# Linear attention and a mixture of experts on one core: scores in passes of 64 keys for two heads, three units a batch, with three engines' queues reordered

## The chip, the core and the metric

The kernel runs on one core of a Trainium2 chip. The metric is the device time of one execution in microseconds (us). Before the change it was 268.1 us, the median of three runs (267.86 to 268.83). The work is done by TensorE (PE; its weight loads stand apart as PEld), VectorE (DVE), ScalarE (ACT), GpSimd (POOL) and the queue of SyncE (SP), which issues transfers. Each takes its instructions in the order in which they are written, and semaphores tie them together.

## The reference

16 batches of 256 tokens with 128 features pass one layer; everything is float32. Cut to what matters:

```python
xn = layernorm(x)
q, k, v = xn @ Wq, xn @ Wk, xn @ Wv          # 16 heads; q and k have 16 features, v has 8
A = (q . k) ** 2 / 16, kept where key <= query
o = (A @ v) / (A.sum(-1) + 1e-5)             # the chunked scan of the reference gives this
x = x + o @ Wo
y = layernorm(x)
logits = y @ gate_w + gate_b                  # 8 experts; softmax, the two best scores
h = relu((y * w_i) @ w1[i] + b1[i]); y_i = h @ w2[i] + b2[i]
x = x + y_i of the chosen expert with the highest number
```

## The kernel before, in words

**Periods.** A list of periods p runs over the batches; in period p each step works on its own batch: `new` = p (projections), `core` = p - 1 (scores), `late` = p - 2 (end of weighing, division), `tail` = p - 3 (output projection, residual, second norm), and for pairs of batches the logits (4 behind), the choice of the expert (5 behind, in odd p) and the scatter of the rows to memory sorted by expert (6 behind). Five blocks, one an engine, write out their order by hand.

**Attention.** Queries and keys lie with their features over the partitions: a strip of 32 partitions holds two heads. `k_sb` exists twice, with every second head's 16 features zeroed (`part_k`, L432 on ScalarE and L686 on VectorE), so one strip gives one head's scores. `score_group` (L1085) takes one of four groups (4 strips, one parity): per strip a matmul of 128 keys by 256 queries and one of the second 128 keys by 128 queries, into four banks of PSUM called `sc`. `square` (L410) squares all 1536 columns into `scores[g]` with ScalarE, `mask` (L560) zeroes keys after the query with GpSimd's affine_select on 1024 of them, and `weigh` (L1106) multiplies with the values, 32 output partitions a strip, into the bank `av`; a column of ones in `v_ext` gives the denominators. The next score group waits for the square (`after(pe, squared, GROUPS * b + g)`, L1096), since `sc` is there once. `spread` (L709) turns `av` into SBUF, `divide` (L715) divides there and transposes again to `oT`, `project_o` (L1160) applies Wo.

**Norms and routing.** `norm1_stats` and `norm1_apply` (L648, L659) are VectorE's, the root is a power on GpSimd (L566). After `residual` (L730) and `norm2_stats` (L737) of a pair, GpSimd takes the root (L575), VectorE computes logits and ranks (`route_logits`, L757, to `route_best`), ScalarE the exponent (L418), VectorE the choice, TensorE counts tokens (`prefix`, L1172), and `scatter` (L583) sends the rows. In period NB VectorE first makes a table of the expert tiles; SP reads it and loads weights and rows. Then 39 tiles of 128 rows pass the experts (from L1264 on).

**Order on ScalarE** in a period: square 0, exponent of the choice's pair, copy_q, square 1, square 2, part_k, place_v, square 3, copy_xnT. **On GpSimd**: mask 0, a first norm's root, mask 1, a second norm's root, mask 2, scatter, mask 3. **In the first period** (L1213) TensorE also does half a weighing of batch 0.

## Time and profile before

| what | value |
|---|---|
| median of three runs | 268.1 us |
| the profiled execution, its span | 267.88 us, 266.1 us |
| granted TensorE clock | 0.998 of full |
| busy share PE, DVE, ACT, POOL | 93, 74, 64, 62% |
| score groups of batch 1 and of batch 15 begin | 18.78 and 163.97 us |
| first matmul of the experts | 179.46 us |
| VectorE: gap, ahead, rank | 0.42 us each |
| VectorE: spread, and from it to the end of divide | 0.70, 2.55 us |
| VectorE: the first table, whole | 3.0 us |

The span runs from the first to the last instruction; the time also holds what lies around it. A row of the timeline gives start, duration, engine, line, what is written from what, and in brackets the idle time before it with the engine that ended it. L1080 is the helper that issues every matmul, so matmuls are told apart by what they write. Rows of one kind that touch are merged.

### The profile page before, as it was taken

Reading aid. Unit: us, or ns where it says so; the run is one execution under the profiler, and the core shown is the slowest. Engines: PE = TensorE matmul, PEld = TensorE weight load, DVE = VectorE, ACT = ScalarE, POOL = GpSimd, SP = SyncE. Lnnn points to the kernel's source line nnn. Section 1 sums busy time; section 2 is a strip of 40 time slices with the busy share of each in tenths; the row PEclk is TensorE's granted clock in tenths of the full one; section 3 lists DMA queues with packets and bytes.
Section 4 is the critical chain, followed back from the end, with each engine's and each line's share of the span. In section 5 each row is a group of like instructions: output and inputs, shape, how many; then the busy total and the mean of one; then the engine's idle time right before and its main releaser. Section 6 shows DMA issues by size and latency. Waiting matters only on the chain.

```text
span 266.1 us, 9039 instructions
## 1 busy us (share of the span) xinstructions
PE 246.9 (93%) x3072; PEld 198.6 (75%) x3072; DVE 198.0 (74%) x715; ACT 169.0 (64%) x311; POOL 165.8 (62%) x190
## 2 busy tenths in 40 slices
PE   6998999999999999999999998887999999999993
PEld 2676777777776776777677766545989999999992
DVE  4777466786899899899799798659888655555552
ACT  2687776776867777677767767534555665656640
POOL 6265555555876976878766766850577774545455
PEclk9999999999999999999999999999999999999999
DMA  3689999999940000000000000446666489767410
GB/s 86 169 277 320 363 357 361 355 358 351 360 132 23 17 6 24 10 14 23 2 23 21 2 23 20 136 129 177 189 178 183 136 256 277 201 185 200 107 39 10
DMA packets 31692, 40.58 MB, mean 153 GB/s; under 512 B 3442, under 2 KB 24468, under 8 KB 31648
## 3 DMA queue, kind: packets, MB, share of 16 engines
q1 hardware_dynamic: 29376, 35.76, 43.9%
q0 software_dynamic: 2272, 4.25, 4.6%
q8 instruction: 26, 0.43, 0.7%
q14 instruction: 18, 0.15, 0.2%
HBM read 17.98 MB, written 22.48 MB: 152 GB/s over the span
## 4 chain that ended last, share of the span: by engine, by line
PE 66%; ACT 17%; DVE 7%; POOL 5%; issue 4%; DVEq 1%; POOLq 0%
PE sc L1080 33%; PE p L1080 22%; ACT scores L413 16%; PE av L1080 8%; PE p L1083 3%; POOL expert_rows L591 2%; POOL scores L563 2%; DVE hT L1008 1%; POOL out L604 1%; DVE logit L764 0%; DVE y_sb L1014 0%; DVE scaled L762 0%; DVE y_sb L1020 0%; POOL rstd L580 0%; DVEq L302 0%
## 5 line engine op out<-in xcount | busy, mean ns | idle before, releaser
L413 ACT ACTIVATE scores<-sc 128x1536 f32<-128x1536 f32 x64 | 92.8, 1451 | 44.8 <-PE sc L1080 44.5
L563 POOL TENSOR_SCALAR_AFFINE_SELECT scores<-scores 128x1024 f32<-128x1024 f32 x64 | 71.1, 1113 | 45.4 <-ACT scores L413 44.6
L1080 PE MATMUL sc<-q_sb,k_sb 32*128 32x256 f32 (+1 forms) x1024 | 59.9, 347 | 9.2 <-ACT scores L413 4.9
L1080 PEld LDWEIGHTS sc<-q_sb,k_sb 32*128 32x128 f32 x1024 | 47.8, 184 | 26.5 <-issue 16.6
L604 POOL DMA_INDIRECT out<-y_sb,xr x39 | 38.5, 987 | 26.1 <-DVE y_sb L1020 21.9
L1080 PE MATMUL av<-scores,v_ext 128*32 128x256 f32 (+1 forms) x1024 | 48.8, 329 | 0.3 <-POOL scores L563 0.2
L513 ACT ACTIVATE hT<-sc,b_sb 128x128 f32<-128x128 f32 x78 | 24.4, 363 | 32.9 <-PE sc L1080 32.9
L1080 PE MATMUL sc<-xwT,w_t 128*128 128x128 f32 x312 | 41.6, 276 | 0.0
L1080 PEld LDWEIGHTS av<-scores,v_ext 128*32 128x32 f32 x1024 | 29.0, 110 | 15.8 <-POOL scores L563 1.0
L1008 DVE TENSOR_SCALAR hT<-sc,b_sb 128x128 f32<-128x128 f32 x78 | 23.8, 346 | 20.8 <-PE sc L1080 18.2
L591 POOL DMA_INDIRECT expert_rows<-rows,slot_i x32 | 32.7, 1023 | 9.9 <-issue 7.6
L1080 PEld LDWEIGHTS sc<-xwT,w_t 128*128 128x128 f32 x312 | 37.9, 192 | 0.1
L1080 PE MATMUL av<-w_sb,hT 128*128 x160 | 22.4, 283 | 0.0
L1080 PE MATMUL p<-w_sb,hT 128*128 x152 | 20.6, 279 | 0.0
L1080 PEld LDWEIGHTS av<-w_sb,hT 128*128 128x128 f32 x160 | 19.4, 191 | 1.3 <-issue 0.2
L506 ACT ACTIVATE xw<-xr 128x128 f32<-128x128 f32 x39 | 19.8, 510 | 0.6 <-issue 0.6
L1080 PEld LDWEIGHTS p<-w_sb,hT 128*128 128x128 f32 x152 | 18.4, 192 | 0.5 <-issue 0.2
L1080 PE MATMUL p<-xnT,wk_sb 128*128 128x256 f32 x62 | 17.6, 406 | 0.6 <-ACT xnT L425 0.6
L663 DVE TENSOR_SCALAR xn<-rows,mv,rstd 128x128 f32<-128x128 f32 x32 | 16.1, 545 | 2.4 <-POOL rstd L572 2.2
L712 DVE STREAM_TRANSPOSE u_sb<-av 128x512 f32<-128x512 f32 x16 | 11.4, 713 | 7.6 <-PE av L1080 7.5
L1080 PE MATMUL p<-xnT,wq_sb 128*128 128x256 f32 x62 | 16.2, 383 | 0.0
L690 DVE TENSOR_SCALAR k_sb<-p,parity 128x512 f32<-128x512 f32 x15 | 11.1, 737 | 5.8 <-ACT k_sb L436 5.8
(147 smaller groups left out, 333.9 us busy)
## 6 DMA issues: line engine op xcount, KB each, us to landing
expert_rows<-pad_rows SPq DMA_DIRECT2D x11, 1572.0 KB, 18.0
w_t<-in_L_ffn_w SPq DMA_DIRECT2D x39, 256.0 KB, 3.5
xr<-expert_rows SPq DMA_DIRECT2D x39, 65.5 KB, 2.4
rows<-in_L_attn_hidden_states SPq DMA_DIRECT2D x16, 128.0 KB, 2.7
out<-y_sb,xr POOLq DMA_INDIRECT x39, 3.2
b_sb<-in_L_ffn_b SPq DMA_DIRECT2D x1, 512.0 KB, 4.4
expert_rows<-rows,slot_i POOLq DMA_INDIRECT x32, 2.5
wk_sb<-in_L_attn_Wk SPq DMA_DIRECT2D x1, 128.0 KB, 2.5
```

The costliest lines, as they stand in the source:

```text
L413: nc.scalar.activation(scores[g][:, :, :, :].rearrange("p c a t -> p c (a t)"), sc[:, :, 0:SW], ACT.Square, scale=Q_SCALE).then_inc(square ...
L506: nc.scalar.activation(xw[t % 2][:, :], xr[t % XR][:, 0:D], ACT.Identity, bias=xr[t % XR][:, MEAN:MEAN + 1], scale=xr[t % XR][:, FACTOR:FA ...
L513: ins = nc.scalar.activation(hT[t % HT][:, c * P:(c + 1) * P], up_bank[t % 2][0][:, c * P:(c + 1) * P], ACT.Relu, bias=b1_sb[:, bass.ds(e ...
L563: nc.gpsimd.affine_select(out=scores[g][:, :, 0:2, :], in_=scores[g][:, :, 0:2, :], compare_op=ALU.is_ge, fill=0.0, base=0, pattern=[[0, G ...
L591: nc.gpsimd.indirect_dma_start(out=region, out_offset=bass.IndirectOffsetOnAxis(ap=slot_i[:, b, j:j + 1], axis=0), in_=rows[:, b, j, :], i ...
L604: nc.gpsimd.indirect_dma_start(out=out.rearrange("b l d -> (b l) d"), out_offset=bass.IndirectOffsetOnAxis(ap=xr[t % XR][:, IDCOL:IDCOL + ...
L663: ins = nc.vector.tensor_scalar(xn[b % 2][:, j, :], rows[:, b, j, 0:D], mv1[:, b, j, 0:1], rstd1[:, b, j:j + 1], ALU.subtract, ALU.mult)
L690: nc.vector.tensor_scalar(k_sb[b % 2][1][:, :], p5[:, :], parity[:, 1:2], None, ALU.mult).then_inc(k_ready[1], 1)
L712: nc.vector.transpose(u_sb[:, :, :, :, :].rearrange("p n g r w -> p g n (r w)"), av[:, :].rearrange("p (g n w) -> p g n w", g=NG, w=STRIP) ...
L1008: ins = nc.vector.tensor_scalar(hT[t % HT][:, c * P:(c + 1) * P], up_bank[t % 2][1][:, at:at + P], b1_sb[:, bass.ds(e * FC + c, 1)], 0.0, ...
L1080: return nc.tensor.matmul(o, lhsT=l, rhs=r, start=start, stop=stop)
L1083: return nc.tensor.transpose(o, i, ident[:, :])
```

## The change

64 keys of two neighbouring heads go in one pass. `k_sb` holds, for each 64 keys, one head's keys with the other's features zeroed and then the reverse: 128 columns that give 64 keys of both heads. Tokens are laid out rotated by 64 on the host, so that keys of chunk c meet an unbroken stretch of queries: 256, 192, 128 or 64. The pieces are grouped in three units a batch of 448, 384 and 448 columns a strip. Only the diagonal blocks are masked, by GpSimd's multiplication with a 0/1 tile, 768, 512 and 768 elements a partition. Values are projected in eight pieces, two parities to two halves of the partitions. The score buffers of units 0 and 1 are doubled; a batch is weighed as one block, one period after its scores. `spread` writes to PSUM, and `divide` reads it there. From batch 4 on x is normalised by ScalarE with a scale and a shift that VectorE makes for pairs. The order of all five queues changes, the scatter goes out one period earlier (`SEND` = 5), and Wo comes with one transfer (its rows and Wv's columns are rearranged on the host). The experts' part stays, but for the bank of one block of idle matmuls. The core of the diff (for the units, `score_group` becomes `score`):

```diff
+    GH = P // STRIP
+    CH = P // 2
+    NK = L // CH
+    PLACE = [(c - 1) % NK for c in range(NK)]
+    MEETS = [(0, L), (0, L - CH), (CH, L - CH), (2 * CH, L - CH)]
+    UNITS = [[(0, 0), (0, 3), (0, 2)], [(0, 1), (1, 1)], [(1, 0), (1, 3), (1, 2)]]
+    NU = len(UNITS)
+    WIDTH = [sum(MEETS[c][1] - MEETS[c][0] for _, c in unit) for unit in UNITS]
...
+        k_sb = [sb(f"k_sb{i}", [P, NG, NK, 2, CH]) for i in range(2)]
+        v_ext = [sb(f"v_ext{i}", [P, NK, H // 2, STRIP]) for i in range(2)]
+        scores = [[sb(f"scores{u}{i}", [P, GH, WIDTH[u]]) for i in range(2 if u < 2 else 1)] for u in range(NU)]
...
+        values = p5[:, 0:NK * VW].rearrange("p (c d) -> p c d", c=NK)
+        projected = [bank[:, 0:NTK * DE].rearrange("p (j d) -> p j d", j=NTK) for bank in (av, p5)]
+        u_ps = p7[:, :].rearrange("p (n g r w) -> p n g r w", n=L // STRIP, g=NG, r=2)
+        def output_bank(b):
+            return projected[0 if b < NB - TAIL else 1]
+        def counted(k):
+            bank, at = (p6, 0) if k < EARLY else (p7, NTK * DE)
+            return bank[:, at:at + (PT + 1) * E]
...
+            def square(b, u):
+                act.wait_ge(scored, NU * b + u + 1)
+                after(act, av_done, b - 1 if u < 2 else b)
+                nc.scalar.activation(unit(b, u)[:, :, :], sc[:, :, 0:WIDTH[u]], ACT.Square,
+                                     scale=Q_SCALE).then_inc(squared, 1)
...
+            def normalise_x(b):
+                act.wait_ge(x_scaled, b // PAIR - 1)
+                act.wait_ge(tn_done, b - 1)
+                for j in range(NTK):
+                    ins = nc.scalar.activation(xn[b % 2][:, j, :], rows[:, b, j, 0:D], ACT.Identity,
+                                               bias=shift1[:, b, j:j + 1], scale=rstd1[:, b, j:j + 1])
+                ins.then_inc(xn_ready, 1)
...
                 square(core, 0)
-                if choice is not None:
-                    exponent(choice)
+                if nxt is not None:
+                    copy_xnT(nxt)
                 if new is not None:
-                    copy_q(new)
+                    part_k(new)
                 square(core, 1)
+                if p + 2 < NB:
+                    normalise_x(p + 2)
+                if logits is not None and p < NB:
+                    exponent(logits)
                 square(core, 2)
                 if new is not None:
-                    part_k(new)
                     place_v(new)
-                square(core, 3)
                 if nxt is not None:
-                    copy_xnT(nxt)
+                    copy_q(nxt)
                 if p == NB:
...
+            def mask(b, u):
+                pool.wait_ge(squared, NU * b + u + 1)
+                if b == 0 and u == 0:
+                    pool.wait_ge(dve_const, 3)
+                own = diagonal(b, u)
+                nc.gpsimd.tensor_tensor(own, own, not_after(own), ALU.mult).then_inc(masked, 1)
...
+                if logits is not None and p < NB:
+                    norm2_root(logits)
+                if roots1 is not None and roots1 > 2:
+                    norm1_root(ln1_count(PAIR * roots1), slice(PAIR * roots1, PAIR * roots1 + PAIR))
+                mask(core, 0)
                 if p == NB:
-                    scatter(send + 1)
+                    norm2_root(logits)
                 if p == 1:
                     norm1_root(ln1_count(PAIR), slice(PAIR, 2 * PAIR))
-                if roots1 is not None and roots1 > 2:
-                    norm1_root(ln1_count(PAIR * roots1), slice(PAIR * roots1, PAIR * roots1 + PAIR))
-                if core is not None:
-                    mask(core, 1)
-                if logits is not None:
-                    norm2_root(logits)
-                if core is not None:
-                    mask(core, 2)
+                mask(core, 1)
                 if roots1 == 2:
                     norm1_root(ln1_count(2 * PAIR), slice(2 * PAIR, 3 * PAIR))
                 if send is not None and p < NB:
                     scatter(send)
-                if core is not None:
-                    mask(core, 3)
+                mask(core, 2)
...
+            nc.gpsimd.memset(triangle[:, :], 1.0)
...
+            def norm1_scales(b):
+                dve.wait_ge(ln1_rstd, ln1_count(b))
+                at = slice(b, b + PAIR)
+                nc.vector.scalar_tensor_tensor(out=shift1[:, at, :], in0=mv1[:, at, :, 0], scalar=-1.0, in1=rstd1[:, at, :],
+                                               op0=ALU.mult, op1=ALU.mult).then_inc(x_scaled, 1)
+                nc.vector.tensor_tensor(std1[:, at, :], ve1[:, at, :], rstd1[:, at, :], ALU.mult)
...
+                if p == 1:
+                    norm1_apply(2)
+                    part_k(1)
+                    norm1_apply(3)
+                    norm1_stats((4, 5), ln1_count(4))
+                    continue
+                if core is None or core < 1:
+                    continue
+                gate_x(core)
+                if choice is not None:
+                    route_sum(choice)
+                    route_score(choice)
+                    route_onehot(choice)
+                if pair_of(p, -2) is not None:
+                    norm1_scales(p + 2)
+                if stats is not None:
                     norm1_stats((PAIR * stats, PAIR * stats + 1), ln1_count(PAIR * stats))
                 if tail is not None:
                     residual(tail)
                     norm2_stats(tail)
+                if p == NB:
+                    first_counts(first)
+                    tiles_before(first)
+                    tiles_passed(first)
+                    tiles_packed(first)
+                    table_done(first, 0, tile_row)
+                if new is not None:
+                    part_k(new)
                 if choice is not None:
-                    route_sum(choice)
-                    route_score(choice)
-                    route_onehot(choice)
-                if nxt is not None and nxt > 1:
-                    norm1_apply(nxt)
-                if p == 1:
-                    norm1_stats((4, 5), ln1_count(4))
+                    route_place(choice)
+                    route_taken(choice)
+                    route_rows(choice)
+                if logits is not None and p < NB:
+                    if logits == 0:
+                        dve.wait_ge(bias_in, 16)
+                    route_logits(logits)
+                    route_ahead(logits)
+                    route_best(logits)
                 if late is not None:
                     spread(late)
                     divide(late)
...
+                for g, c, lo, hi, at in pieces(u):
+                    for n in range(GH):
+                        strip = slice(STRIP * n, STRIP * (n + 1))
+                        last = mm(sc[:, n, at], k_sb[b % 2][strip, g, PLACE[c], :, :].rearrange("p r t -> p (r t)"),
+                                  q_sb[b % 2][strip, g * L + lo:g * L + hi])
...
+            def weigh(b):
+                pe.wait_ge(v_ready, b + 1)
+                after(pe, u_ready, b)
+                after(pe, x2_ready, min(b, NB - TAIL))
+                def weigh_piece(u, g, c, lo, hi, at):
+                    for n in range(GH):
+                        ins = mm(av[STRIP * n:STRIP * (n + 1), g * L + lo:g * L + hi],
+                                 v_ext[b % 2][:, PLACE[c], GH * g + n, :], unit(b, u)[:, n, at], start=c == 0, stop=c == 1)
+                    return ins
+                both = list(pieces(1))
+                pe.wait_ge(masked, NU * b + 1)
+                for piece in pieces(0):
+                    weigh_piece(0, *piece)
+                pe.wait_ge(masked, NU * b + 2)
+                weigh_piece(1, *both[0])
+                pe.wait_ge(masked, NU * b + 3)
+                for piece in pieces(2):
+                    weigh_piece(2, *piece)
+                weigh_piece(1, *both[1]).then_inc(av_done, 1)
...
+                for c in range(NK):
+                    for r in range(2):
+                        last = mm(values[CH * r:CH * (r + 1), c, :], xnT[b % 2][:, c * CH:(c + 1) * CH], wv_sb[:, r, :])
...
+                score(0, 0)
                 turn_output()
                 project_half(first_k[1], wk_sb, 1, k_done)
                 gate_output()
                 project_half(first_q[1], wq_sb, 1, q_done)
                 transpose_xn(1)
-                score_group(0, 1)
+                score(0, 1)
                 project_q(1)
                 project_v(0)
-                score_group(0, 2)
+                score(0, 2)
+                transpose_xn(2)
                 project_k(1)
                 project_v(1)
-                score_group(0, 3)
-                weigh(0, 0)
-                weigh(0, 1)
-                transpose_xn(2)
+                project_q(2)
...
+                score(core, 0)
                 if tail is not None:
                     project_o(tail)
-                if new is not None and new > 0:
-                    project_q(new)
-                score_group(core, 1)
-                if late is not None:
-                    weigh(late, 2)
-                    weigh(late, 3)
-                score_group(core, 2)
-                if new is not None and new > 0:
+                if nxt is not None:
+                    transpose_xn(nxt)
+                if new is not None:
                     project_k(new)
+                if p == NB:
+                    weigh(late)
+                score(core, 1)
                 if choice is not None:
                     prefix(choice)
-                if new is not None and new > 0:
+                if p < NB:
+                    weigh(late)
+                score(core, 2)
+                if new is not None:
                     project_v(new)
-                if nxt is not None and nxt > 0:
-                    transpose_xn(nxt)
-                if p == NB:
-
-                    stay_busy(5, p5[:, :])
-                score_group(core, 3)
-                weigh(core, 0)
-                weigh(core, 1)
+                if nxt is not None:
+                    project_q(nxt)
```

## Rows read from the trace of the kernel before

**Rows 1.** the page, part 1: busy time, share of the span and instructions of each engine

```profile
PE 246.9 (93%) x3072; PEld 198.6 (75%) x3072; DVE 198.0 (74%) x715; ACT 169.0 (64%) x311; POOL 165.8 (62%) x190
```

**Rows 2.** timeline, window 98 to 122 us: start, us, engine, line, operation, [idle before]

```profile
101.83 0.94 PE L1080 MATMUL sc<-q_sb,k_sb 32*128 32x256 f32 x16 [0.22 <-ACT scores L413]
...
102.69 0.73 PE L1080 MATMUL p<-wo_sb,oT 128*128 128x136 f32 x4
102.82 1.45 ACT L413 ACTIVATE scores<-sc 128x1536 f32<-128x1536 f32 x1 [0.87 <-PE sc L1080]
...
104.41 0.94 PE L1080 MATMUL sc<-q_sb,k_sb 32*128 32x256 f32 x16
...
105.28 1.51 PE L1080 MATMUL av<-scores,v_ext 128*32 128x256 f32 x32
...
112.12 0.94 PE L1080 MATMUL sc<-q_sb,k_sb 32*128 32x256 f32 x16 [0.23 <-ACT scores L413]
```

**Rows 3.** timeline, window 0 to 30 us

```profile
2.02 0.29 POOL L550 TENSOR_SCALAR_AFFINE_SELECT before<-before 128x128 bf16<-128x128 bf16 x1
...
18.78 0.94 PE L1080 MATMUL sc<-q_sb,k_sb 32*128 32x256 f32 x16
```

**Rows 4.** timeline, window 155 to 200 us, the hand-over to the experts

```profile
163.97 0.94 PE L1080 MATMUL sc<-q_sb,k_sb 32*128 32x256 f32 x16 [0.23 <-ACT scores L413]
...
166.55 0.14 DVE L921 CAST expert_i<-p 1x3 int32<-1x3 f32 x1
...
169.14 2.44 SPq L359 DMA_DIRECT2D w_t<-in_L_ffn_w  x4
...
175.10 2.36 SPq L364 DMA_DIRECT2D xr<-expert_rows  x4
...
179.46 1.12 PE L1080 MATMUL sc<-xwT,w_t 128*128 128x128 f32 x8
```

**Rows 5.** the chain that ended last: start us, us, what

```profile
199.14 0.89 PE sc L1080 x8
```

**Rows 6.** the page, part 5: costliest groups, xcount, busy us, mean ns, idle before

```profile
L413 ACT ACTIVATE scores<-sc 128x1536 f32<-128x1536 f32 x64 | 92.8, 1451 | 44.8 <-PE sc L1080 44.5
L563 POOL TENSOR_SCALAR_AFFINE_SELECT scores<-scores 128x1024 f32<-128x1024 f32 x64 | 71.1, 1113 | 45.4 <-ACT scores L413 44.6
```

**Rows 7.** groups by line and shape of the whole span

```profile
L506 ACT ACTIVATE xw<-xr 128x128 f32<-128x128 f32 x39 | 19.8, 510 | 0.6 <-issue 0.6
...
L425 ACT COPY xnT<-p 128x256 f32<-128x256 f32 x16 | 5.9, 368 | 1.9 <-PE p L1083 1.9
```

**Rows 8.** timeline, windows 98 to 122 and 155 to 200 us: statistics, root, masks, logits

```profile
103.90 0.86 DVE L651 BATCH_NORM_STATS2 stats<-rows 128x6 f32<-128x128 f32 x4
...
105.10 0.39 DVE L732 TENSOR_TENSOR rows<-p,rows 128x256 f32<-128x256 f32 x1
...
105.61 0.48 DVE L740 BATCH_NORM_STATS2 stats<-rows 128x6 f32<-128x128 f32 x2
106.13 0.25 DVE L744 BATCH_NORM_AGGREGATE rows<-stats 128x2 f32<-128x6 f32 x2
...
108.31 1.04 POOL L580 TENSOR_TENSOR rstd<-ve,minus_half 128x4 f32<-128x4 f32 x1
108.49 0.42 DVE L723 TENSOR_TENSOR o_sb<-u_sb,rden 128x256 f32<-128x256 f32 x1
...
110.72 0.22 DVE L762 TENSOR_TENSOR scaled<-raw,rstd 128x32 f32<-128x32 f32 x1
...
173.28 1.04 POOL L580 TENSOR_TENSOR rstd<-ve,minus_half 128x4 f32<-128x4 f32 x1
...
174.30 2.16 POOL L563 TENSOR_SCALAR_AFFINE_SELECT scores<-scores 128x1024 f32<-128x1024 f32 x2
174.35 1.09 DVE L762 TENSOR_TENSOR scaled<-raw,rstd 128x32 f32<-128x32 f32 x1 [2.13 <-POOL rstd L580]
...
175.48 1.03 DVE L764 TENSOR_TENSOR logit<-scaled,gb_sb 128x32 f32<-128x32 f32 x1
```

More of the change, by code:

```diff
@@ L49, in attention_moe_kernel @@
     DE = D + E
+    VW = D // 2 + E
     ROWW = D + 3
@@ L988, in _ @@
                     first_left(first)
-                if new is not None and new > 0:
-                    part_k(new)
-                    gate_x(new)
-                if choice is not None:
-                    route_place(choice)
-                    route_taken(choice)
-                    route_rows(choice)
-                if logits is not None:
-                    if logits == 0:
-                        dve.wait_ge(bias_in, 16)
                     route_logits(logits)
@@ L1083, in transpose, with pieces, score @@
                 return nc.tensor.transpose(o, i, ident[:, :])
-            def score_group(b, g):
-                if b == 0 and g == 0:
+            def pieces(u):
+                at = 0
+                for g, c in UNITS[u]:
+                    lo, hi = MEETS[c]
+                    yield g, c, lo, hi, slice(at, at + hi - lo)
+                    at += hi - lo
+            def score(b, u):
+                if b == 0 and u == 0:
                     pe.wait_ge(half_q_ready, 1)
-                if b == 0 and g < 2:
-                    pe.wait_ge(half_k_ready[g], 1)
-                if g == (2 if b == 0 else 0):
+                    pe.wait_ge(half_k_ready[0], 1)
+                    pe.wait_ge(half_k_ready[1], 1)
+                if u == (1 if b == 0 else 0):
@@ L1104, in score_group @@
[L1104 to L1119 removed]
+                    pe.wait_ge(k_ready[0], b + 1)
@@ L1148, in project_v @@
             def project_v(b):
-                after(pe, x2_ready, b - 2)
-                after(pe, raw_ready, b)
+                if b == 0:
+                    pe.wait_ge(half_k_ready[1], 1)
+                else:
+                    pe.wait_ge(k_ready[1], b + 1)
                 if b == 0:
@@ L1155, in project_v @@
                     pe.wait_ge(wv_in, 16)
-                for j in range(NTK):
-                    last = mm(projected[:, j, :], xnT[b % 2][:, j * P:(j + 1) * P], wv_sb[:, :])
+                for c in range(NK):
+                    for r in range(2):
+                        last = mm(values[CH * r:CH * (r + 1), c, :], xnT[b % 2][:, c * CH:(c + 1) * CH], wv_sb[:, r, :])
                 last.then_inc(v_done, 1)
```

203 lines of the change are left out of this document (93 added, 110 removed).

## The prediction, made before the changed kernel was run

> **What bounds the kernel now.** I read the engine table first, then the costliest groups, then the timeline of two steady periods, then first period and hand-over. TensorE is busy 93% of the span, no other engine over 74% [rows 1]: that looks like a matmul bound, and for the experts' part (from 179.46 on) it is. The attention part has another limit. Its timeline shows one score group of four (0.94 us), the projections of o and q started at 102.69 in the same window as the square at 102.82 (1.45), and the next score group at 104.41, 0.14 after that square ended at 104.27; the same at 112.12 [rows 2]. `sc` is one buffer: scores, square, next scores run in series, and TensorE's other work fits into the square. One turn is 104.41 - 101.83 = 2.58; four make the period, 112.12 - 101.83 = 10.29. Over the 14 periods from batch 1's first score group (18.78) to batch 15's (163.97) it is 10.37 [rows 3, 4], the count matmuls of every other period included. So a period shrinks with fewer or shorter turns, and grows with whatever ScalarE must wait for between two squares.
>
> **Matmuls.** Columns fall from 6144 to 5120 per batch on both sides, the matmuls stay 32. Eight 128-column expert records take 0.89 us in a run of them [rows 5], 0.11 each; a 256-column one costs twice that, 0.216. Four strips run side by side, each matmul as two records: an old group is 2 x 0.216 + 2 x 0.11 = 0.65 and 0.21 of switching, which is the 0.86 between 101.83 and 102.69 [rows 2]. Units 0 and 2 (256, 64, 128 columns): between 0.97 and 1.08, as the 64-column ones take 0.055 or are held at 0.11 by the next weights; I take 1.08. Unit 1 (2 x 192): 0.86. Weighing becomes one block: 2 x 2 x (0.216 + 0.055 + 0.11 + 0.162) + 0.2 = 2.4, against 2 x 1.51 [rows 2]. The value projection becomes 8 small matmuls: 0.5 if its halves run side by side as the strips do, 1.0 if not; I take 0.5, and a switch of 0.2.
>
> **ScalarE.** 1536 elements cost 1.45 us [rows 6]. From the 256-element copy at 0.368 [rows 7] that is 0.85 ns an element, so 1792 cost 1.67. A batch pays 1.67 + 1.45 + 1.67 = 4.79 instead of 5.80. Added: normalising x, 2 x 0.51 by the experts' row; placing v becomes two copies of 256 elements, 0.7, where it was two of 128 [rows 7]. ScalarE stands at some 8.2 us a period, below any period found here.
>
> **The new period, times from its first score.** A turn is the scores to the last record, 0.33 until the square starts, the square, 0.14. Unit 0: square 1.27 to 2.94 (it also waits for copy_q), next scores 3.08; TensorE's o, transposes and k fit (2.8). The copy of xnT (0.37) and k's half (512 elements, 0.6 to 0.7) end at 4.0, square 1 runs 4.05 to 5.53. TensorE: unit 1 until 3.9, weighing until 6.3: here it is the bound. Unit 2: square 7.5 to 9.17, next period 9.3; v and q (1.9 after 7.4) fit. So 9.3 us, and 9.7 with a count (0.25 of work, 0.2 of switching), where nothing else comes late.
>
> **What comes late.** In even periods exponent(logits) now stands in ScalarE's queue between square 1 and square 2, in the same period as its inputs; the old kernel read it a period later. Its chain: VectorE does gate_x when v is placed (until 0.95), the scales (two SBUF inputs; the last mask of the period before still runs, 1.65), std (1.85), two batches' statistics (1.2 to the residual's start at 105.10), residual and its logits, statistics of the tail batch (0.39 + 0.16 + 0.8): 4.6. GpSimd's root, its addition and the power of 1.04: 1.35, so 5.95 [rows 8]. Undisturbed, four VectorE steps of 0.2 end at 6.95 and the exponent at 7.2, before 7.5: free by 0.3 us. But GpSimd has mask 0 and mask 1 right behind the root, both squares long done, and VectorE's `scaled` and `logit` have two SBUF inputs. The old trace shows this configuration once: root until 174.32, two masks 174.30 to 176.46, `scaled` 1.09 and `logit` 1.03 us, each ending with a mask; undisturbed `scaled` took 0.22 [rows 8].
>
> The trace has no multiplied mask. Bounds: affine_select took 0.29 for 128 elements [rows 3] and 1.11 for 1024 [rows 6], so 0.92 ns an element and 0.17; 768 and 512 elements cost 0.88 and 0.64 at one read an element, 1.58 and 1.11 if the second operand is read as dearly. I take the upper, since two tensors are read. `scaled` ends at 7.55, `logit` at 8.7, `shifted` at 9.2, the exponent at 9.45, square 2 at 11.15, period 11.3. The last two even periods (12 and 14) have no two-batch statistics: 10.1. VectorE then owes gap, ahead, rank and best (1.6), spread (0.7) and divide with its transpose (1.6), so oT comes at 13.1, 1.8 into the next period instead of by 1.1: the odd period is 9.7 + 0.65 = 10.35. There the delay may also push onehot into mask 0 (3.0 to 4.7), with residual and weighing behind it: 11.2 at worst.
>
> The Trainium skill (GPSIMD Engine Reference, Elementwise side-by-side cycle accounting) gives about 2.6 cycles an element for a two-input op, 4497 ns for 2048; an estimate from it is 1.7 and 1.2 us, and the even period would be 11.5. The skill (SBUF — State Buffer, SBUF: two separate sides) also says that the loser "fully blocks" for a whole instruction. The masks' rows agree; the root's row does not, since `o_sb` ran 0.42 beside a 1.04 us power [rows 8].
>
> **First period.** GpSimd gets a memset, a select of 0.29 [rows 3] and two more iotas ahead of the first root, 0.7 in all; unit 0 waits for both halves of k (+0.5): first scores at 9.5, over 1 us later. Unit 1 needs the second half of k, which ScalarE makes only behind the longer square and a copy: 13.9. Unit 2 at 16.7; project_k until 18.7; then project_v(1) waits for part_k(1), which stands behind square 2 (until 19.55) and the copy of xnT on ScalarE and then on VectorE: 21.45. With q behind it batch 1's scores start at 23.3, not 18.78: +4.5. The old first period did half a weighing (1.5) that is now done in the next one, inside the 9.3.
>
> **Hand-over.** From batch 15's first scores to the first expert matmul it was 15.5: the table (3.0 of VectorE) ready at 2.7, weights issued from 5.2, rows from 11.1, held by the last scatters [rows 4]. The scatter is a period earlier, but the table is now made behind residual and statistics, at 6.2; with 2.5 until the queue has read it and 2.4 for the weights, rows go out at 11.1 again. So 15.5 stays; oT of the last batch comes 0.6 earlier. The experts' part is as before. Fewer SP transfers at the start and the values out of p7 are hidden.
>
> **Sum.** 23.3 + periods 2 and 3 at 9.2 and 9.3 + 4 x 11.3 + 2 x 10.1 + 6 x 10.35 = 169.3, against 163.97: +5.3; -0.6; span 266.1 + 4.7 = 270.8. The profiled execution took 267.88, 1.8 outside its span and 0.2 under the median of 268.1: 272.6, say 273.
>
> **Rivals.**
> (1) No collision: a multiplied mask does not hold VectorE, or the logits slip ahead of it. For it: the root beside `o_sb`. Against: the masks' rows. Then 23.3 + 18.5 + 6 x 9.3 + 6 x 9.7 = 155.8: -8.2 - 0.6, 259.
> (2) Masks at the lower bound: exponent at 8.2, even periods 10.05 and 9.3, odd 10.2: 161.8, so 265.
> (3) The late logits run through in full: odd periods 11.2, 278. It decides once onehot falls into mask 0. It is the slow side's far end; GpSimd's load (masks 4.3, scatters 2.5, a root 1.35) leaves it no slack either.
> (4) The change doesn't shorten TensorE's work: short pieces wait for weights and v's halves run in turn. Some 0.5 us a period where TensorE is the bound, so (1) becomes 266 to 268 and the forecast hardly moves, since ScalarE sets it.
>
> **Chances.** Forecast 0.43, (3) 0.13, (1) 0.25, (2) 0.11, (4) on top of (1) 0.08. A change under 0.5% (1.3 us) can't be told from none. Slower 0.56, same 0.08, faster 0.36. Range 259 to 280, from no collision to past the full knock-on; the forecast's own range is 269 to 278.
>
> **What would show it.** Right: `scaled` and `logit` at over 1 us in the groups, each ending with a mask; ScalarE idle before the third square of even periods, released by VectorE's `shifted`; periods alternating above 10; batch 1's scores at 23. Wrong: `scaled` at 0.2, periods of 9.3 to 9.7 and a third square that waits for TensorE. A mask of 768 elements under 1 us points to (2).

## The result and the profile after

The changed kernel takes 286.4 us (median of 10 runs, 282.3 to 290.7) against 268.3 us before in the same series (267.7 to 268.8): the ratio is 1.063, 95% interval 1.059 to 1.067. Medians are over all runs, but ratios set only the runs within 1.5% of each kernel's fastest against each other, which are two of ten in `half_masks`, and none is given where one run alone qualifies. The profiled execution took 285.5 us, its span is 283.8. The forecast was 273 with a range of 259 to 280: the sign and the first collision were right, what followed in the odd periods was not, and the time was missed by 13 us. The runs scatter over 8 us where they scattered over 1, and TensorE's granted clock lies at 0.907 to 0.958, where it was 0.998; run by run time and clock do not go together (282.3 us at 0.941, 285.5 at 0.958). The page, part 1 and the granted clock in 40 slices, which answers to [rows 1]:

```profile
PE 244.8 (86%) x3254; PEld 198.7 (70%) x3254; DVE 204.4 (72%) x709; ACT 168.7 (59%) x319; POOL 172.8 (61%) x178
...
PEclk9997999979979997995999999997999999999999
```

No engine is busier than before as a share. TensorE's busy time fell by 2.1 us, though part of it ran at a lower clock, and the span gained 17.7. Groups of costly instructions (count, busy us, mean ns, idle before): the masks that replace L563 of [rows 6], the squares that replace L413, and five VectorE operations.

```profile
L611 POOL TENSOR_TENSOR scores<-scores,causal 128x768 f32<-128x768 f32 x32 | 58.1, 1816 | 19.5 <-ACT scores L444 19.3
L611 POOL TENSOR_TENSOR scores<-scores,causal 128x512 f32<-128x512 f32 x16 | 20.4, 1272 | 14.9 <-ACT scores L444 14.9
L444 ACT ACTIVATE scores<-sc 128x1792 f32<-128x1792 f32 x32 | 53.2, 1661 | 23.3 <-PE sc L1151 21.9
L824 DVE TENSOR_TENSOR scaled<-raw,rstd 128x32 f32<-128x32 f32 x8 | 11.2, 1400 | 3.7 <-POOL rstd L626 3.4
L875 DVE TENSOR_TENSOR onehot<-key,chosen 128x32 bf16<-128x32 f32 x8 | 9.2, 1146 | 0.3
L826 DVE TENSOR_TENSOR logit<-scaled,gb_sb 128x32 f32<-128x32 f32 x8 | 7.5, 943 | 0.3
L741 DVE SCALAR_TENSOR_TENSOR shift<-mv,rstd 128x4 f32<-128x4 f32 x6 | 7.2, 1192 | 1.2 <-POOL rstd L618 1.0
L868 DVE TENSOR_TENSOR score<-expo,rsum 128x32 f32<-128x32 f32 x8 | 1.5, 186 | 0.2
```

`score` (0.19 us) is what such an operation costs alone. `scaled`, `logit`, `onehot` and `shift` are as small or smaller and take five to eight times as long. What that does to a period, in the timeline of one even and one odd period (start, us, engine, line, [idle before]), beside [rows 2]:

```profile
91.86 1.16 PE L1151 MATMUL sc<-q_sb,k_sb 32*128 32x256 f32 x24 [0.16 <-ACT scores L444]
92.20 1.82 POOL L611 TENSOR_TENSOR scores<-scores,causal 128x768 f32<-128x768 f32 x1
92.77 1.29 DVE L741 SCALAR_TENSOR_TENSOR shift<-mv,rstd 128x4 f32<-128x4 f32 x1
95.36 0.43 DVE L794 TENSOR_TENSOR rows<-av,rows 128x256 f32<-128x256 f32 x1
97.07 1.04 POOL L626 TENSOR_TENSOR rstd<-ve,minus_half 128x4 f32<-128x4 f32 x1
98.10 3.03 POOL L611 TENSOR_TENSOR scores<-scores,causal 128x768 f32<-128x768 f32 x2
98.15 1.81 DVE L824 TENSOR_TENSOR scaled<-raw,rstd 128x32 f32<-128x32 f32 x1 [0.84 <-POOL rstd L626]
100.00 1.20 DVE L826 TENSOR_TENSOR logit<-scaled,gb_sb 128x32 f32<-128x32 f32 x1
101.67 0.23 ACT L451 ACTIVATE expo<-shifted 128x32 f32<-128x32 f32 x1 [3.67 <-DVE shifted L830]
101.81 1.65 ACT L444 ACTIVATE scores<-sc 128x1792 f32<-128x1792 f32 x1
103.60 1.16 PE L1151 MATMUL sc<-q_sb,k_sb 32*128 32x256 f32 x24 [2.29 <-ACT scores L444]
103.68 1.83 POOL L611 TENSOR_TENSOR scores<-scores,causal 128x768 f32<-128x768 f32 x1
104.53 0.42 DVE L785 TENSOR_TENSOR o_sb<-p,rden 128x256 f32<-128x256 f32 x1
104.99 0.45 DVE L790 STREAM_TRANSPOSE oT<-o_sb 128x256 f32<-128x256 f32 x1
105.48 0.73 PE L1151 MATMUL av<-wo_sb,oT 128*128 128x136 f32 x4 [0.73 <-DVE oT L790]
105.79 1.04 POOL L618 TENSOR_TENSOR rstd<-ve,minus_half 128x4 f32<-128x4 f32 x1
106.14 0.19 DVE L868 TENSOR_TENSOR score<-expo,rsum 128x32 f32<-128x32 f32 x1
106.43 1.92 PE L1151 MATMUL p<-xnT,wk_sb 128*128 128x256 f32 x4
106.81 1.86 DVE L875 TENSOR_TENSOR onehot<-key,chosen 128x32 bf16<-128x32 f32 x1
106.81 1.80 POOL L611 TENSOR_TENSOR scores<-scores,causal 128x768 f32<-128x768 f32 x1
108.28 1.51 PE L1151 MATMUL sc<-q_sb,k_sb 32*128 32x192 f32 x16
108.91 0.42 DVE L794 TENSOR_TENSOR rows<-av,rows 128x256 f32<-128x256 f32 x1
109.94 2.38 PE L1151 MATMUL av<-scores,v_ext 128*32 128x256 f32 x64
115.29 1.16 PE L1151 MATMUL sc<-q_sb,k_sb 32*128 32x256 f32 x24 [0.16 <-ACT scores L444]
```

Read it in pairs: `shift` ends (94.06) when the mask of 92.20 ends (94.02); `scaled` and `logit` end when masks 0 and 1 end; ScalarE has idled 3.67 us for the exponent, with its third square behind it; TensorE's next scores come after 2.29 us of waiting. In the odd period `onehot` starts with mask 0 and ends with it, and the residual, which the weighing needs, comes behind it. Meanwhile TensorE runs for the most part at 1.2 GHz: the windows' rows (stretch, length, busy time and count of PE, PEld, DVE, ACT, POOL, granted clock, DMA share, GB/s) show its wait and then the clock.

```profile
102.00:104.00 2.00, 0.40 (x8) 0.43 (x12) 1.85 (x5) 1.99 (x3) 1.68 (x3) 1.00 0.10 34
106.00:108.00 2.00, 2.00 (x8) 1.45 (x7) 1.86 (x5) 0.85 (x2) 2.00 (x2) 0.52 0.00 0
```

Where the 13.0 us between the forecast span (270.8) and the measured one lie, from the first scores of each batch:

| part | forecast | measured | miss |
|---|---|---|---|
| batch 1's first scores | 23.3 | 26.78 | +3.5 |
| periods 2 and 3 | 18.5 | 18.67 | +0.2 |
| even periods 4 to 10 | 4 x 11.3 | 46.26 | +1.06 |
| even periods 12, 14 | 2 x 10.1 | 20.24 | 0 |
| odd periods 5 to 15 | 6 x 10.35 | 69.89 | +7.8 |
| from batch 15's first scores (181.84) to the end | 101.5 | 101.96 | +0.5 |

### The profile page after: what moved, and what is told of

It is laid out like the page before. It is cut to its first block, busy times and chain, and to the rows that moved or that the text cites. A ratio compares the mean times of both kernels' runs of the same rounds, so it can differ in the third digit from the quotient of the medians.

```text
span 283.8 us, 9383 instructions
## 1 busy us (share of the span) xinstructions
PE 244.8 (86%) x3254; PEld 198.7 (70%) x3254; DVE 204.4 (72%) x709; ACT 168.7 (59%) x319; POOL 172.8 (61%) x178
## 4 chain that ended last, share of the span: by engine, by line
PE 50%; DVE 31%; issue 7%; ACT 5%; POOL 5%; DVEq 0%; ACTq 0%; POOLq 0%
PE sc L1151 19%; PE av L1151 16%; PE p L1151 12%; DVE scaled L824 4%; ACT scores L444 4%; DVE logit L826 3%; PE p L1154 2%; POOL rstd L626 2%; DVE shift L741 2%; DVE p L774 2%; DVE stats L802 2%; DVE rows L794 1%; DVE onehot L875 1%; ACT v_ext L483 1%; DVE stats L698 1%
## 5 line engine op out<-in xcount | busy, mean ns | idle before, releaser
L611 POOL TENSOR_TENSOR scores<-scores,causal 128x768 f32<-128x768 f32 (+1 forms) x48 | 78.3, 1634 | 34.4 <-ACT scores L444 34.2
L444 ACT ACTIVATE scores<-sc 128x1792 f32<-128x1792 f32 (+1 forms) x48 | 76.4, 1591 | 31.3 <-PE sc L1151 29.8
L1151 PE MATMUL sc<-q_sb,k_sb 32*128 32x128 f32 (+3 forms) x1024 | 55.4, 344 | 18.6 <-ACT scores L444 15.7
L1151 PEld LDWEIGHTS sc<-q_sb,k_sb 32*128 32x128 f32 x1024 | 44.1, 197 | 37.1 <-issue 28.7
L1151 PE MATMUL av<-scores,v_ext 128*32 128x256 f32 (+3 forms) x1024 | 39.0, 304 | 2.3 <-DVE raw L796 2.1
L1151 PEld LDWEIGHTS av<-scores,v_ext 128*32 128x32 f32 x1024 | 27.0, 111 | 11.2 <-issue 5.4
L1151 PE MATMUL p<-xnT,wk_sb 128*128 128x256 f32 x62 | 20.1, 454 | 0.6 <-ACT xnT L456 0.6
L1151 PE MATMUL p<-xnT,wq_sb 128*128 128x256 f32 x62 | 19.0, 430 | 0.0
L623 POOL TENSOR_SCALAR ve<-rows 128x4 f32<-128x4 f32 x8 | 1.8, 229 | 23.6 <-DVE rows L806 23.6
L774 DVE STREAM_TRANSPOSE p<-av 128x512 f32<-128x512 f32 x16 | 11.7, 728 | 5.1 <-PE av L1151 4.6
```

Source lines behind the costliest of these rows:

```text
L444: nc.scalar.activation(unit(b, u)[:, :, :], sc[:, :, 0:WIDTH[u]], ACT.Square, scale=Q_SCALE).then_inc(squared, 1)
L611: nc.gpsimd.tensor_tensor(own, own, not_after(own), ALU.mult).then_inc(masked, 1)
L774: nc.vector.transpose(u_ps.rearrange("p n g r w -> p g n (r w)"), av[:, :].rearrange("p (g n w) -> p g n w", g=NG, w=STRIP)).then_inc(u_re ...
L1151: return nc.tensor.matmul(o, lhsT=l, rhs=r, start=start, stop=stop)
```

## The experiments

Before each stands its edit against the changed kernel, unless another is named. Ratios are to the kernel before, with 95% intervals.

### Is it the masks? `short_masks`, `half_masks`

```diff
-                own = diagonal(b, u)
+                own = diagonal(b, u)[:, :, :, 0:4]
```

In `half_masks` it is 0:32; the multiplier is cut alike.

> The changed kernel, but each mask multiplies only the first 4 of the 64 queries of a diagonal block, so most of the masking is left out and a mask takes some 0.2 us instead of 1.8 or 1.3. Theory A (VectorE's steps with two SBUF inputs wait for the masks, and ScalarE's exponent, oT, onehot and the residual wait for them): `scaled`, `logit` and `onehot` fall to 0.2 us each, even periods from 11.3 to 11.7 down to 9.3 to 9.6, odd ones from 11.2 to 12.3 down to 9.7 to 10: 16 to 20 us less, 266 to 270. Theory B (the slower TensorE clock after its waits, or TensorE's small matmuls, make the periods long): the steps get short but the time stays over 280.

Measured: 259.7 us, ratio 0.966 (0.959 to 0.972); even periods 9.14, odd 9.37. That is the first rival's 259, its periods forecast at 9.3 and 9.7; the time is below the 266 to 270 expected here. With masks this short the rest of the change, the longer order of ScalarE's queue included, gains 8 us: the masks' length turns -3.4% into +6.3%.

> The changed kernel with each mask multiplication over 32 of the 64 queries of its halves (half of the masking is left out). Theory A (GpSimd's multiplication holds back VectorE's two-input operations for as long as it runs, so the loss goes with its duration): a mask of about 0.9 us for 768 elements; two thirds or more of the 26.6 us between this change (286.4) and the kernel whose masks cover 4 queries (259.7) are gone, since a mask that ends within VectorE's slack costs nothing: 262 to 270 us, even periods 9.2 to 10. Theory B (the cost comes with the number of multiplications that start, or with their place in GpSimd's order, not their length): 280 to 286 us.

Measured: median 269.1 us (262.3 to 270.8), ratio 0.978 (0.967 to 0.988). Masks of 384 elements take 1.00 us, periods are 9.14 to 9.26 even and mostly 10.1 to 10.35 odd. Two thirds of the loss are gone by the medians, and three quarters between batch 1's and batch 15's first scores in the profiled executions (155.1 us in the changed kernel, 136.4 here, 130.3 in `short_masks`): duration is what counts, and an even period has slack for a hold of 1 us, not of 1.8. The larger masks in `half_masks` (first line) and in `short_masks` (second):

```profile
L611 POOL TENSOR_TENSOR scores<-scores,causal 128x384 f32<-128x384 f32 x32 | 31.9, 998 | 27.0 <-ACT scores L444 26.8
L611 POOL TENSOR_TENSOR scores<-scores,causal 128x48 f32<-128x48 f32 x32 | 8.5, 264 | 41.4 <-ACT scores L444 41.4
```

### Would another order do? `exp_after_sq2`, `residual_first`, `scales_only`

```diff
+                square(core, 2)
                 if logits is not None and p < NB:
                     exponent(logits)
-                square(core, 2)
```

> The changed kernel with ScalarE's exponent of the logits behind square 2 instead of ahead of it. If the place in ScalarE's queue is the whole of the loss: even periods fall by the 2 us and nothing comes back, 12 to 14 us less, 272. If VectorE's chain to oT is as late as ScalarE's (my reading of the trace: oT is ready 1.8 us into the next period): even periods fall to 9.5 or so, the next odd period grows by the same 2 us as project_o waits for oT, 0 to 4 us less, 281 to 286.

Measured: 285.0 us, ratio 1.060 (1.056 to 1.064). This is the second case expected. The middle even periods fell to 9.3 to 9.7 and the odd ones rose to 13.6 to 15.2. Taking the exponent out of ScalarE's way moves the wait one period on, to `oT`, since VectorE still spends 3 us in two operations of 0.2.

In `residual_first` the odd periods do residual and statistics ahead of the choice, and TensorE's counts stand behind the weighing.

```diff
+                if tail is not None and choice is not None:
+                    residual(tail)
+                    norm2_stats(tail)
                 if choice is not None:
                     route_sum(choice)
...
-                if tail is not None:
+                if tail is not None and choice is None:
                     residual(tail)
                     norm2_stats(tail)
...
-                if choice is not None:
-                    prefix(choice)
                 if p < NB:
                     weigh(late)
+                if choice is not None:
+                    prefix(choice)
```

> The changed kernel; in odd periods VectorE does residual and norm2_stats ahead of the choice (sum, score, onehot), and TensorE counts behind the weighing. Theory A: the residual no longer waits behind the onehot that a mask holds, so the weighing starts 1 to 1.5 us earlier in the six odd periods, 10.4 to 11 for 11.2 to 12.3: 4 to 8 us less, 278 to 281. Rival (the odd period is set by oT and the clock): within 2 us of the changed kernel.

Measured: 286.6 us, ratio 1.071 (1.064 to 1.079). That is the rival's time, not the 278 to 281 of theory A. `onehot` was free (0.19 us), and the middle periods were 11.3 to 12.9 all the same: `shift` was now held 1.74 us on the mean, and TensorE's granted clock was 0.73 and 0.74 over the two odd periods 7 and 9. Freed in one place, VectorE ran into a mask in another.

`scales_only` puts `shift` and `std1` behind the residual and its statistics.

```diff
-                if pair_of(p, -2) is not None:
-                    norm1_scales(p + 2)
                 if stats is not None:
                     norm1_stats((PAIR * stats, PAIR * stats + 1), ln1_count(PAIR * stats))
                 if tail is not None:
                     residual(tail)
                     norm2_stats(tail)
+                if pair_of(p, -2) is not None:
+                    norm1_scales(p + 2)
```

> The changed kernel with norm1_scales of the next pair moved behind the residual and its statistics, nothing in PSUM. If the move alone pays, it is worth the 4.8 us that lie between psum_steps (266.3) and psum_scales (261.5): 281 to 283 us. Rival: while the choice is held back by the masks the odd period has no use for it: 285 to 289 us.

Measured: 279.0 us, ratio 1.035 (1.028 to 1.042): more than I expected. The move takes `shift` out of the mask that runs at the period's start; in an even period the root comes 1.3 us sooner, and the period is 10.46 instead of 11.74.

```profile
94.86 0.13 DVE L741 SCALAR_TENSOR_TENSOR shift<-mv,rstd 128x4 f32<-128x4 f32 x1
95.04 0.23 POOL L623 TENSOR_SCALAR ve<-rows 128x4 f32<-128x4 f32 x1 [1.48 <-DVE rows L806]
95.35 1.04 POOL L626 TENSOR_TENSOR rstd<-ve,minus_half 128x4 f32<-128x4 f32 x1
96.42 1.83 DVE L824 TENSOR_TENSOR scaled<-raw,rstd 128x32 f32<-128x32 f32 x1 [0.50 <-POOL rstd L626]
```

`scaled` is still held by the mask. This run also has an odd period with TensorE at full clock throughout (first scores at 101.89, the next at 113.31), and it is 11.42 us: a late `oT` and a held `onehot` make an odd period that long without the clock.

### Which operands are held? `psum_steps`, `psum_scales`, `psum_choice`

For the first six pairs the results of the small steps lie in free columns of a PSUM bank, so that each two-input step has at most one input in SBUF; two copies a pair are added.

```diff
+                if k < EARLY:
+                    dve.wait_ge(x2_ready, PAIR * k + PAIR)
+                    nc.vector.tensor_copy(inside("raw", k, None), raw_k).then_inc(raw_copied, 1)
+                    dve.wait_ge(raw_copied, k + 1)
+                    raw_k = inside("raw", k, None)
...
-                then(1, nc.vector.tensor_tensor(scaled[:, :, :], of_pair(raw, k).rearrange("p b j e -> p (b j) e"),
+                then(1, nc.vector.tensor_tensor(scaled_k, raw_k,
                                                 wide(flat(of_pair(rstd2, k))), ALU.mult))
```

> The changed kernel with all masks, but VectorE's steps of the choice of experts (scaled, logit, shifted, gap, ahead, best, score, key, onehot, picked, place) each take at least one of their two inputs from PSUM, for the first six pairs of batches, at the price of two small copies a pair. Theory A1 (the hold is on VectorE's operations that read both inputs from SBUF): these no longer wait for masks, even periods 9.2 to 10, odd periods 9.7 to 10.5, 261 to 268 us. Theory A2 (GpSimd's multiplication holds any two-input operation of VectorE, wherever its inputs lie): 284 to 290 us, as before the edit, or a little over it by the copies.

Measured: 266.3 us (261.9 to 269.6), ratio 0.981 (0.975 to 0.988). The masks are whole and as long as before the edit, and 20 us are gone: the hold is on VectorE operations that read both inputs from SBUF. What is left shows in two even periods of 10.35 and in odd ones of 9.9 (period 5 is longer, see below): `shift` still reads two tensors in SBUF and is held, 1.60 us on the mean.

> As psum_steps, and norm1_scales of the next pair stands behind the residual and its statistics in the odd periods. Theory A1: the odd periods are 0.3 to 0.8 us shorter than in psum_steps if the path from oT to the residual's norm sets their length, 258 to 266 us. Rival: the odd periods are set by TensorE's own work, and the time is within 1 us of psum_steps.

Measured: 261.5 us (256.9 to 264.7). The odd periods shrink by 0.5 us, as expected of the first theory, and the two long even ones by 1.2: 9.14 and 9.37, the lengths of `short_masks`, with whole masks. Only period 5 stays long, 11.66 us in `psum_steps` and 11.25 here, with TensorE idle for 1.5 us inside the weighing and no releaser in the profile; why is open. The timeline of an even period, to be held against that of 91.86 to 103.60 above:

```profile
102.82 1.16 PE L1187 MATMUL sc<-q_sb,k_sb 32*128 32x256 f32 x24 [0.16 <-ACT scores L446]
106.75 1.04 POOL L628 TENSOR_TENSOR rstd<-ve,minus_half 128x4 f32<-128x4 f32 x1
107.78 3.04 POOL L613 TENSOR_TENSOR scores<-scores,causal 128x768 f32<-128x768 f32 x2
107.89 0.20 DVE L853 TENSOR_TENSOR p<-p,rstd 128x32 f32<-128x32 f32 x1 [0.46 <-POOL rstd L628]
108.13 0.19 DVE L855 TENSOR_TENSOR logit<-p,gb_sb 128x32 f32<-128x32 f32 x1
108.58 0.19 DVE L859 TENSOR_TENSOR shifted<-logit,p 128x32 f32<-128x32 f32 x1
```

The same two multiplications, 0.20 and 0.19 us in the middle of the same two masks, where they took 1.81 and 1.20. `psum_choice` keeps of `psum_steps` only the half in the odd periods.

> Of psum_steps only the half that lies in the odd periods: score, key, onehot, picked and place take one operand from PSUM, the logits' steps (scaled, logit, shifted, gap, ahead, best) keep both in SBUF. If both places of the collision cost what the ledger gives them, the odd periods fall from 11.7 to 9.9 to 10.3 us and the even ones of batches 3 to 9 stay at 11.2 to 11.6: 273 to 279 us. Rival: the two are one chain (a batch late in an even period makes the next odd one long), then both stay long, 283 us or more, or both fall, 268 us or less.

Measured: median 283.6 us (277.7 to 287.0), which is the rival: four of the six odd periods became 12.55 to 12.58, although `onehot` now took 0.19. One row of the windows says why:

```profile
105.00:112.00 7.00, 6.51 (x51) 4.98 (x51) 5.34 (x21) 3.96 (x7) 5.10 (x5) 0.55 0.03 10
```

The late logits of the even period make TensorE wait, and for most of the 7 us behind that wait it is granted 1.2 GHz; busy 6.51 of 7.00, it is now the bound. The changed kernel itself shows this once, in period 11: `onehot` came just ahead of mask 0 and was free, and the period is the longest of all, 12.26 us, with TensorE at 1.2 GHz for 6 us. A row of the windows and two of the timeline:

```profile
127.02:129.00 1.98, 1.98 (x24) 1.69 (x24) 1.83 (x7) 1.05 (x3) 1.96 (x3) 0.50 0.10 34
130.23 0.19 DVE L875 TENSOR_TENSOR onehot<-key,chosen 128x32 bf16<-128x32 f32 x1
130.90 1.80 POOL L611 TENSOR_TENSOR scores<-scores,causal 128x768 f32<-128x768 f32 x1 [0.65 <-ACT scores L444]
```

Period 15 had a granted clock of 1.00 in every profile and separates the other two parts: 9.36 us with nothing held (`psum_scales`), 9.84 with the logits held and `onehot` free (`psum_choice`), 11.16 with both held (the changed kernel). So an odd period pays 0.5 us for the late logits as such, 1.3 for the held `onehot`, and the clock comes on top where it falls; hold and clock hide part of each other. All of it comes from the held logits, and goes when they are free.

### The first period: `head_busy`, `psum_head`, `psum_head2`, `psum_head_busy`

`head_busy` adds empty matmuls to TensorE's waits in the first period of the changed kernel.

```diff
+                stay_busy(2, sc[:, 0, :])
...
+                stay_busy(5, p5[:, :])
...
+                stay_busy(4, p7[:, :])
```

> The changed kernel with blocks of idle matmuls in the three waits of TensorE in the first period (2 ahead of the first scores, 5 ahead of unit 1, 4 ahead of the second value projection), into banks that nothing reads. If the first period lasts 16.2 us because TensorE runs at half its clock after waiting: batch 1's scores start some 2 to 3 us earlier (24 for 26.8) and the time falls by as much. If it lasts so by its waits on k alone: batch 1's scores stay at 26.8 or come later by the blocks, and the time stays.

Measured: 281.5 us, ratio 1.048 (1.044 to 1.051), 4 us under the changed kernel by the ratios; its profile, taken of the longest of its runs (284.6), shows batch 1's scores at about 26.4, hardly sooner. Neither case expected fits both, and where the 4 us come from stays open.

`psum_head` is `psum_scales` with the second halves of batch 0's keys and queries ahead of its first scores on TensorE, ScalarE and VectorE.

```diff
+                project_half(first_k[1], wk_sb, 1, k_done)
+                pe.wait_ge(gate_made, 1)
+                project_half(first_q[1], wq_sb, 1, q_done)
                 score(0, 0)
+                transpose_xn(1)
+                pe.wait_ge(q_ready, 1)
                 turn_output()
-                project_half(first_k[1], wk_sb, 1, k_done)
                 gate_output()
-                project_half(first_q[1], wq_sb, 1, q_done)
-                transpose_xn(1)
                 score(0, 1)
```

> psum_scales with a shorter first period: the second halves of batch 0's keys and queries are projected and turned ahead of its first unit's scores, not behind them. Unit 1's scores then start at about 14.4 us and not 16.4, and with the whole chain 2 us earlier batch 1's first scores at 24 to 25 us and not 26.8: 258 to 260.5 us. Rival: the first period is set by ScalarE's and TensorE's copies and projections of batches 1 and 2 behind it, then less than 0.7 us is gained.

Measured: 260.5 us, ratio 0.957 (0.948 to 0.966), and 260.4, 0.959 (0.952 to 0.966), in a second series (`psum_head_again`). The second unit's scores start at 12.42, not 16.39, but the median is only 1 us under that of `psum_scales`, which is inside the scatter of both. In the two profiled executions of the same kernel batch 1's scores lie at 25.70 and 23.17, with TensorE at 1.2 GHz from 18.6 to 28.8 in the first. `psum_head2` also moves batch 1's first scores ahead of the two projections.

```diff
                 project_k(1)
+                score(1, 0)
                 project_v(1)
                 project_q(2)
```

> As psum_head, and batch 1's first scores and square stand ahead of the values' projection of batch 1 and the queries' of batch 2. If the order of TensorE's queue sets the end of the first period, batch 1's first scores start at 21 to 22 us and the time is 1 to 2.5 us under psum_head: 256 to 259 us. Rival: the work put behind is needed at once, and batch 1's second unit or batch 2's transposes wait for it: the same time as psum_head within 0.7 us.

Measured: 262.2 us, ratio 0.968 (0.961 to 0.974). Batch 1's scores start at 23.34, batch 2's at 38.98 instead of 35.79 and 32.31: the work put behind was needed at once. The time does not tell it from `psum_head` (the intervals overlap).

```diff
                 score(0, 2)
+                stay_busy(4, p7[:, :])
                 transpose_xn(2)
                 project_k(1)
+                stay_busy(3, p7[:, :])
```

> psum_head with seven empty matmuls in TensorE's waits of the first period (four behind the third unit's scores, three behind batch 1's keys). In psum_head's trace TensorE is granted 1.2 GHz from 18.6 to 28.8 us, behind a wait of 2.4 us; 11 us of work there run at 1.4 to 1.9 times their length at 2.4 GHz. If the wait is what lowers the clock, it stays at 2.4 GHz, batch 1's first scores start at 23 to 24.5 us and not 25.7, and the time is 2 to 4 us under psum_head in the same call: 256 to 259 us. Rival: the first period is bound by rows that arrive and by the other engines, then batch 1's scores start within 0.7 us of 25.7 and the time is the same within 1 us.

> The same kernel as psum_head, beside the one with the empty matmuls on the same chip: 258 to 262 us, 0.955 to 0.975 of the kernel before.

Measured on one chip: 256.8 us (255.5 to 258.9), ratio 0.955 (0.949 to 0.961), against 260.4 (257.5 to 264.4) without the empty matmuls. All six runs with them lie below the median of those without, but both profiled executions have batch 1's scores at the same place (23.20 and 23.17). So the medians favour the empty matmuls, the intervals overlap, and that they keep the clock up in the first period is not shown; of the 1.9 us between the two profiled spans 1.1 lies in period 5 (9.92 and 10.98), behind the first. `psum_head_busy` is 4.5% faster than the kernel before.

## Where the forecast was right, and the step that failed

- **The turn model held.** 9.14 and 9.37 us where nothing is late (`short_masks`, `psum_scales`), forecast 9.3 and 9.7; the squares 1.66 and 1.45, as worked out; value projection 0.72 with its halves side by side. Rival (4) is out.
- **The collision was found, and without it there is no loss.** `short_masks` and `psum_scales` give 259.7 and 261.5. Its places in the even period were right, each step 0.4 to 0.6 late (exponent until 10.04 and not 9.45).
- **Mis-sized: the mask.** 1.82 and 1.27 us, not 1.58 and 1.11. The bound doubled affine_select's 0.92 ns an element; 384 and 768 elements (1.00 and 1.82) give 2.13. The estimate from the Trainium skill (GPSIMD Engine Reference, Elementwise side-by-side cycle accounting), 4497 ns for 2048 elements, is 1.7 us for 768, and scaled in the same way 1.1 for 512, not the 1.2 of the forecast; its 11.5 for an even period is nearer to the measured mean of 11.56 than the 11.3 of the sum.
- **Failed: the odd period at 10.35.** The forecast let the late logits push `oT` and stopped there; "the delay may also push onehot into mask 0" got a chance of 0.13 as a rival. It fell into mask 0 in five of the six odd periods (1.61 to 1.86 us; 0.19 in period 11), and the odd periods took 11.65 on the mean. VectorE has no slack once `oT` ends 1.8 us into the period: `onehot` follows at 3.2, and so does mask 0, which stands behind GpSimd's root (until 106.83), and the root behind the late last mask of the batch before (103.68 to 105.51). The 0.65 for the late `oT` was near what period 15 shows for it alone (0.5); the held `onehot` adds 1.3 there. The hold was one chain through both periods, and the two should have been one case. With rival (3)'s 11.2 five of the 7.8 us are told; the rest lies in periods 5 to 11, whose granted clock was 0.74 to 0.86.
- **Not in the sum: the clock.** The trace before had 0.998, and nothing of the forecast asked what a new wait of TensorE would do to it. Its price in the odd periods overlaps with the hold; in `psum_choice` and in period 11 it shows without a held `onehot`. The first period's +3.5 fits it as well. `residual_first` leaves the first period as it is, and its three units began at 9.39, 13.89 and 16.47 us, batch 1's value projection at 21.43: forecast 9.5, 13.9, 16.7 and 21.45. There only the last stretch ran at 1.2 GHz, and batch 1's scores came at 24.36. In the changed kernel's profile the same steps came at 10.58, 16.43, 19.00 and 23.86; its first scores took 2.09 us instead of 1.16, its queries 2.08 instead of 1.13. For the queries the granted clock is 0.50. For the first scores the record has 1.00; `short_masks`, whose scores took 1.97, has 0.50 in 10 to 12 us, so a low clock is the likely reason in both, not shown in this one. Over all profiles batch 1's scores lie between 23.2 and 28.9.

```profile
10.58 2.09 PE L1151 MATMUL sc<-q_sb,k_sb 32*128 32x256 f32 x24 [1.12 <-DVE k_sb L755]
...
24.78 2.08 PE L1151 MATMUL p<-xnT,wq_sb 128*128 128x256 f32 x4
26.78 1.41 PE L1151 MATMUL sc<-q_sb,k_sb 32*128 32x256 f32 x20
```

- **Priced too low: the scales.** The forecast had `shift` run against the last mask of the period before, and put it on the path (until 1.65; measured 2.20). It took that hold as given; `scales_only` shows that another order avoids it and is worth 7 us.
- **The hand-over** is as before within 0.2 us (101.96 against 102.1 from batch 15's scores to the end); the 0.6 us expected there did not come.

## What to carry to other kernels

GpSimd's masks, 1 to 1.8 us long, held VectorE's operations with two SBUF inputs to their own end. Before moving such work to GpSimd, list those operations of VectorE that can start beside it, and follow the first delay round the loop until it has died out or met the next GpSimd operation. Keep one operand of the small ones in PSUM, or place them where GpSimd is idle. And when a step makes TensorE wait as long as here (2.1 to 2.3 us), price its next microseconds at 1.2 GHz as well as at 2.4.

## What the runs showed of the hardware

- GpSimd multiplies two float32 tiles at 2.13 ns an element (1.82 us for 768), affine_select passes one at 0.92.
- One input in PSUM is enough to leave the hold: 0.19 to 0.20 us beside a mask, 1.2 to 1.8 with both in SBUF. The changed kernel's own timeline had it already: beside the mask of 103.68, `o_sb`, which reads PSUM and SBUF, took its 0.42 us, and the transpose to `oT`, with one input, its 0.45. A fifth small operation with both inputs in SBUF, `rows<-taken,rstd` (L904), was held too, 1.16 to 1.22 us in three odd periods. The Trainium skill (SBUF — State Buffer, SBUF: two separate sides) gives two SBUF inputs as the condition, and that the loser waits out the whole instruction; both agree with these rows.
- A 1.04 us power on GpSimd did not hold `score`, which reads two tensors in SBUF (0.19 us at 106.14), as it had not held `o_sb` in [rows 8]. The Trainium skill (SBUF — State Buffer, SBUF: two separate sides) covers any GpSimd operation that reads SBUF; the measurement decides, and why the power is different stays open.
- Behind TensorE's wait of 2.29 us before the scores of 103.60 the granted clock fell to 0.52 in 106 to 108 us and 0.62 in 108 to 110. In the changed kernel's profile all four waits of 2.05 to 2.29 us ahead of an odd period were followed by such a fall (0.74 to 0.86 over the period), the two of 1.13 and 1.16 were not. It is not a matter of the wait alone: in `scales_only` two of three waits of 1.5 us were followed by it.
- The changed kernel scatters by 3% from run to run, the kernel before by 0.4% in the same series and by 1.6% in another (267.8 to 271.9 us, its granted clock 0.995 to 1.00), with one run of 809 us besides. `half_masks` scatters by 3% too, at clocks of 0.962 to 0.993. So the scatter is not the clock alone, and its cause stays open.
